# A mixture-of-experts block on one Trainium2 core: expert token blocks of 128 rows instead of 256

## The chip, the cores and the metric

The kernel runs on one core of one Trainium2 chip. The metric is the time of one execution on the device in microseconds (us). Where several runs were made their median is given. The engines are called as the profile calls them: PE (TensorE, matmuls), PEld (its weight loads, which overlap PE), DVE (VectorE), ACT (ScalarE), POOL (GpSimd) and SP (SyncE, which issues most DMAs). PEq or PEldq is the instruction sequencer of PE.

## The reference

The block adds a gated cross attention to the tokens, and then a gated mixture of experts. Two batches of 1024 tokens with 256 features attend to 77 context tokens with 16 heads; then each token goes through its two best of eight experts (256 to 1024 to 256 with gelu).

```python
def moe(x, gate_w, w1, w2):
    gate_probs = softmax(einsum('bnd,de->bne', x, gate_w), axis=-1)
    top_k_probs, top_k_idx = jax.lax.top_k(gate_probs, 2)
    top_k_weights = top_k_probs / sum(top_k_probs, axis=-1, keepdims=True)
    comb = sum(one_hot(top_k_idx, 8) * top_k_weights[..., None], axis=2)
    h = gelu(einsum('bnd,edf->benf', x, w1))
    expert_out = einsum('benf,efd->bend', h, w2)
    return einsum('bne,bend->bnd', comb, expert_out)

x = x + tanh(g_xattn[0]) * attention(layernorm(x), ctx_1024, mask, q_w, q_b, k_w, k_b, v_w, v_b)
x = x + tanh(g_ffn[0]) * moe(layernorm(x), gate_w, w1, w2)
```

Only the two chosen experts of a token have a weight other than zero in `comb`, so the kernel computes 2 x 2048 = 4096 token rows instead of eight experts for every token.

## The kernel before

The program of each engine is written out by hand in its own function, and the engines are joined by semaphores. There are three stages.

In the first stage the 2048 tokens pass in 16 tiles of 128 through the attention. At the same time the weights of the experts are loaded and split into a high and a low 16-bit half (`W`, scaled by 256), the router picks two experts per token, and POOL scatters each normalised token (256 values, again as a high and a low half, 1 KB a row) to the list of its expert in the DRAM array `token_rows`.

The second stage works on the experts in blocks of MB = 256 rows. How many rows an expert has is known only at run time, so the number of blocks is fixed at what is needed in the worst case, NB = 2 x 2048 / 256 + 8 - 1 = 23 (L49). DVE computes for each block its expert and its first row and puts both in the table `blk` (L1213 to L1245); blocks that are left over read rows of zeros. SP writes a block of zero rows behind each list (L359 to L362), so that a block may reach over the end of its list. For each block:

- SP reads the first row from `blk` into a register and loads the rows (`load_block`, L368), at most two blocks ahead.
- PE transposes them, four 128x128 tiles for each 128 rows (`load_x`, L858), and DVE copies the result to `xbT` (L1263).
- The up product (`up`, L869): PE reads the block's expert into a register (L871), and for each of 8 slices of 128 hidden features and each of two halves of the 256 inputs it multiplies three pairs of halves: high times high, high times low, low times high. The weights are the stationary operand, whose address depends on the register, and the token columns move. That is 48 matmuls of 256 columns. They go to NQ = 4 PSUM banks `hbank` (`pQ` and the three of `pS`), two slices of 128 hidden features in each.
- ACT takes the gelu of each bank (L680), and DVE splits the result into two halves, `hidS` (L1272, L1274).
- The down product (`down`, L886): the hidden values are stationary and the expert's weights move. For 8 slices, three pairs of halves and MH = 2 groups of 128 rows these are 48 matmuls of 256 columns, into one bank of `pP`.
- ACT copies that bank to SBUF (`y_copy`, L688) and SP stores it to `expert_out` (L378).

PE's order in the loop (L913) is: transposes of block j + 1, up product of block j, down product of block j - 1. So the gelu and the split of a block have the time of one up product. The loop body holds two blocks, and NB is odd in both versions, with three blocks ahead of the loop.

In the third stage POOL gathers the two output rows of each token from `expert_out`, DVE adds them with their weights to the token (L1294, L1297), and SP stores the result.

Of the kernel before, what the change touches and what calls it, by code (L numbers as in the profile page):

```python
# [6 lines left out]
F16 = mybir.dt.float16  # L7
BF16 = mybir.dt.bfloat16
I32 = mybir.dt.int32
ACT = mybir.ActivationFunctionType  # L10
ALU = mybir.AluOpType
AX = mybir.AxisListType

P = 128
MB = 256
EPS = 1e-5
WSCALE = 256.0
QSCALE = 16.0
# [4 lines left out]
def at(t, n=1):  # L23

    return bass.ds(t, n)

def flamingo_moe_block(nc, x, ctxT, mask, g_xattn, g_ffn, wqT, q_b, wkT, k_b, wvT, v_b, gate_w, w1, w2, out):
    B, L, D = x.shape
# [5 lines left out]
    KD = D // P  # L35
# [12 lines left out]
    PARTS = [(0, 0, 0, 0, 6), (1, 0, 0, 6, 2), (1, 2 * LK, 1, 0, 4), (2, 0, 1, 4, 4)]  # L48
    NB = 2 * B * L // MB + E - 1  # L49
    MH = MB // P  # L50
    QF = 512 // MB
    NQ = KF // QF
    CAP = B * L + MB
    DUMP = (E - 1) * CAP + B * L
    GT = UNROLL
# [4 lines left out]

    xs = nc.dram_tensor("token_rows", [E * CAP, 2 * D], F16).ap()
    ys = nc.dram_tensor("expert_out", [NB * MB, D], F32).ap()

    with ExitStack() as ctx:
        def sb(name, shape, dt):
            return ctx.enter_context(nc.sbuf_tensor(name, shape, dt))
# [4 lines left out]
        def sem(name):  # L71
            return ctx.enter_context(nc.semaphore(name))
# [17 lines left out]
        xn2 = sb("xn2", [P, GT, D], F32)  # L90
# [3 lines left out]
        lent = {"probT": [probT[:, :], 0],  # L94
                "prob": [prob[:, :, :].rearrange("p a b -> p (a b)"), 0]}

        def setup_view(n, where="probT"):
# [27 lines left out]
        bexp = setup_view(NB, "spare")[0:1, :]  # L125
        brow = setup_view(2 * NB, "spare")[0:1, :].rearrange("p (s j) -> p s j", s=2)

        hid = lent["prob"][0][:, 0:NQ * 512].rearrange("p (q n) -> p q n", q=NQ)
        hidS = kbd[:, :, :, :, :].rearrange("p b g s n -> p (b g s n)")[:, 0:NQ * 2 * 512].rearrange(
            "p (q s n) -> p q s n", q=NQ, s=2)  # L130
        xb = rows[:, :, :].rearrange("p (a h) d -> p a h d", a=2)
        xbT = probT[:, 0:2 * D * MH].bitcast(F16).rearrange("p (a s k n) -> p a s k n", a=2, s=2, k=KD)
        rows_late = probT[:, 0:GT * D].bitcast(F16).rearrange("p (t d) -> p t d", t=GT)
        yb = xn2[:, :, :].rearrange("p (a h) d -> p a h d", a=2)
        picks = spare.rearrange("p (t c d) -> p t c d", c=2, d=D)
        gate = sb("gate", [P, KD, E], F32)
        ident = sb("ident", [P, P], F32)
# [60 lines left out]
        hbank = [pQ, pS[:, 0, :], pS[:, 1, :], pS[:, 2, :]]  # L198
        ybank = [pP[:, 0, :], pP[:, 1, :]]
        tbank = [pT[:, :], pO[:, :]]  # L200
# [92 lines left out]
        def some(count):  # L293

            return not isinstance(count, int) or count > 0
# [30 lines left out]
        def _(sp):  # L326
# [79 lines left out]
        def _(pool):  # L406
# [155 lines left out]
        def _(act):  # L562
# [108 lines left out]

            attention_steps(act, step)

            def gelu(j):
                for q in range(NQ):
                    act.wait_ge(h_ps, j * NQ + q + 1)

                    if some(j * NQ + q + 1 - NQ):
                        act.wait_ge(h_lo, j * NQ + q + 1 - NQ)
                    act.activation(hid[:, q, :], hbank[q][:, 0:512], ACT.Gelu_apprx_tanh,  # L680
                                   scale=1.0 / WSCALE).then_inc(h_act, 1)

            def y_copy(j, a, i):
                act.wait_ge(h_used, (j + 1) * NQ)

                if some(i * 16):
                    act.wait_ge(y_out[a], i * 16)
                act.activation(yb[:, a, :, :].rearrange("p h d -> p (h d)"), ybank[a], ACT.Copy).then_inc(y_sb, 1)  # L688

            gelu(0)  # L690
            gelu(1)
            y_copy(0, 0, 0)
            gelu(2)
            y_copy(1, 1, 0)
            with act.Fori(0, (NB - 3) // 2) as i:
                for u in range(2):
                    gelu(i * 2 + u + 3)
                    y_copy(i * 2 + u + 2, u % 2, i + u // 2 + 1)
            y_copy(NB - 1, (NB - 1) % 2, (NB - 1) // 2)

# [2 lines left out]
        def _(pe):  # L703
# [165 lines left out]
            def up(j, a):  # L869

                pe.reg_load(ereg, blk[0:1, 0, at(j)])  # L871
                e = pe.snap(ereg, min_val=0, max_val=E - 1)
                pe.wait_ge(xbT_sb, j + 1)
                for q in range(NQ):

                    if some(j * NQ + q + 1 - NQ):
                        pe.wait_ge(h_act, j * NQ + q + 1 - NQ)
                    for f in range(QF * q, QF * (q + 1)):
                        dst = hbank[q][:, (f % QF) * MB:(f % QF + 1) * MB]
                        for n, (k, ws, xp) in enumerate([(k, ws, xp) for k in range(KD)  # L880
                                                         for ws, xp in ((0, 0), (0, 1), (1, 0))]):
                            mm = pe.matmul(dst, We[:, at(e), k, ws, f * P:(f + 1) * P].rearrange("p o n -> p (o n)"),  # L882
                                           xbT[:, a, xp, k, :], start=(n == 0), stop=(n == 3 * KD - 1))
                    mm.then_inc(h_ps, 1)

            def down(j, a):  # L886

                pe.reg_load(ereg, blk[0:1, 0, at(j)])
                e = pe.snap(ereg, min_val=0, max_val=E - 1)

                if some(j - 1):
                    pe.wait_ge(y_sb, j - 1)

                for q in range(NQ):
                    pe.wait_ge(h_lo, j * NQ + q + 1)
                    for f in range(QF * q, QF * (q + 1)):
                        for hp, ws in ((0, 0), (1, 0), (0, 1)):
                            for h in range(MH):
                                mm = pe.matmul(ybank[a][:, h * D:(h + 1) * D],  # L899
                                               hidS[:, q, hp, (f % QF) * MB + h * P:(f % QF) * MB + (h + 1) * P],  # L900
                                               We[:, at(e), 2 + f // (KF // 2), ws, f % (KF // 2) * D:(f % (KF // 2) + 1) * D
                                                  ].rearrange("p o n -> p (o n)"),
                                               start=(f + hp + ws + h == 0),
                                               stop=(f == KF - 1 and ws == 1 and h == MH - 1), skip_group_check=True)
                    mm.then_inc(h_used, 1)
# [19 lines left out]
        def _(dve):  # L925
# [332 lines left out]
            def xb_copy(j, a):  # L1258
                dve.wait_ge(xbT_ps, j + 1)

                if some(j * NQ - NQ):
                    dve.wait_ge(h_ps, j * NQ - NQ)
                dve.tensor_copy(xbT[:, a, :, :, :].rearrange("p s k n -> p (s k n)"),  # L1263
                                tbank[a].bitcast(F16)).then_inc(xbT_sb, 1)

            def split(j):
                for q in range(NQ):
                    dve.wait_ge(h_act, j * NQ + q + 1)

                    if some(j * NQ + q + 1 - NQ):  # L1270
                        dve.wait_ge(h_used, j * NQ + q + 1 - NQ)
                    dve.tensor_copy(hidS[:, q, 0, :], hid[:, q, :]).then_inc(h_hi, 1)  # L1272
                    dve.wait_ge(h_hi, j * NQ + q + 1)
                    dve.tensor_tensor(hidS[:, q, 1, :], hid[:, q, :], hidS[:, q, 0, :], ALU.subtract).then_inc(h_lo, 1)  # L1274

            xb_copy(0, 0)
            xb_copy(1, 1)
            split(0)
            xb_copy(2, 0)
            split(1)  # L1280
            with dve.Fori(0, (NB - 3) // 2) as i:
                for u in range(2):
                    xb_copy(i * 2 + u + 3, (u + 1) % 2)
                    split(i * 2 + u + 2)
            split(NB - 1)

            def combine(t, a, r, i):
# [50 lines left out]
```

## Time and profile before

| what | us |
|---|---|
| median of 3 timed runs | 556.84 |
| lowest and highest of them | 554.3, 557.69 |
| span of the profiled execution | 560.8 |
| PE busy in the profiled execution | 434.7 |
| DVE, ACT, POOL busy | 312.3, 190.9, 148.4 |

The profile is that of one execution, from its first to its last instruction. The page gives no other time for this execution, so its own time stands beside the median of the timed runs, which is 4.0 us lower than the span. A matmul's start is recorded and its end is modelled, so that the distance between starts tells what a matmul costs, and the duration that is listed (0.273 us for 256 columns) is longer, since matmuls overlap. Instructions of a sequencer (register operations, branches, loads of registers) are not counted as busy time of an engine; the view of a single line lists them.

### The profile page before, as it was taken

Reading aid. Unit: us, or ns where it says so; the run is one execution under the profiler, and the core shown is the slowest. Engines: PE = TensorE matmul, PEld = TensorE weight load, DVE = VectorE, ACT = ScalarE, POOL = GpSimd, SP = SyncE. Lnnn points to the kernel's source line nnn. Section 1 sums busy time; section 2 is a strip of 40 time slices with the busy share of each in tenths; the row PEclk is TensorE's granted clock in tenths of the full one; section 3 lists DMA queues with packets and bytes.
Section 4 is the critical chain, followed back from the end, with each engine's and each line's share of the span. In section 5 each row is a group of like instructions: output and inputs, shape, how many; then the busy total and the mean of one; then the engine's idle time right before and its main releaser. Section 6 shows DMA issues by size and latency. Waiting matters only on the chain.

```text
span 560.8 us, 11478 instructions
## 1 busy us (share of the span) xinstructions
PE 434.7 (78%) x3540; PEld 361.1 (64%) x3541; DVE 312.3 (56%) x691; ACT 190.9 (34%) x339; POOL 148.4 (26%) x185
## 2 busy tenths in 40 slices
PE   2359999995899996019999999999999999990000
PEld 2227767573777775018998898889889988880000
DVE  1674678988978887714543554455345435432322
ACT  2254567673755553103223222222322222220000
POOL 6552225433643564840000000000000000006761
PEclk9755579895955697559999999999999999995555
DMA  7999500000100010361111112111111211103542
GB/s 250 330 358 315 171 0 1 2 2 1 42 34 0 19 56 20 119 218 39 40 59 55 37 37 72 40 37 56 56 37 37 75 37 37 37 20 114 149 131 75
DMA packets 34801, 45.11 MB, mean 80 GB/s; under 512 B 3404, under 2 KB 30618, under 8 KB 34778
## 3 DMA queue, kind: packets, MB, share of 16 engines
q1 hardware_dynamic: 30776, 36.16, 19.4%
q0 software_dynamic: 3152, 8.65, 4.9%
q8 instruction: 12, 0.20, 0.1%
q10 hardware_dynamic: 850, 0.01, 0.1%
q14 instruction: 11, 0.09, 0.1%
HBM read 30.13 MB, written 14.68 MB: 80 GB/s over the span
## 4 chain that ended last, share of the span: by engine, by line
PE 62%; DVE 14%; issue 9%; POOL 5%; DMA 4%; SPq 3%; ACT 2%; DVEq 1%; another core or an unknown queue 0%; ACTq 0%; POOLq 0%
PE pP L899 21%; PE pS L882 16%; PE pQ L882 6%; PE pS L847 5%; PE pO L751 3%; POOL token_rows L488 3%; PE pP L742 2%; PE pS L844 2%; PE pQ L802 2%; SPq L399 2%; DVE mx L1117 1%; DMA prob<-in_v_b 1%; POOL W L549 1%; SPq L396 1%; PE pO L865 1%
## 5 line engine op out<-in xcount | busy, mean ns | idle before, releaser
L899 PE MATMUL pP<-W,kbd 128*128 x1104 | 124.1, 273 | 0.0
L899 PEld LDWEIGHTS pP<-W,kbd 128*128 128x128 f16 x1104 | 108.0, 98 | 12.5
L1272 DVE CAST kbd<-prob 128x512 f16<-128x512 f32 x92 | 39.3, 427 | 126.7 <-PE pP L899 124.1
L549 POOL DMA_INDIRECT W<-expert_out,csloti x32 | 31.0, 968 | 272.5 <-DMA expert_out<-xn 262.0
L882 PE MATMUL pS<-probT,W 128*128 128x256 f16 x828 | 94.1, 273 | 0.0
L882 PEld LDWEIGHTS pS<-probT,W 128*128 x828 | 81.0, 98 | 9.4
L511 POOL TENSOR_TENSOR W<-W 128x1024 f16<-128x1024 f32 (+1 forms) x20 | 46.7, 2341 | 100.4 <-ACT W L655 100.0
L1274 DVE TENSOR_TENSOR kbd<-prob,kbd 128x512 f16<-128x512 f32 x92 | 63.7, 692 | 3.2
L680 ACT ACTIVATE prob<-pS 128x512 f32<-128x512 f32 x69 | 41.2, 597 | 47.6 <-PE pS L882 47.6
L688 ACT ACTIVATE xn<-pP 128x512 f32<-128x512 f32 x23 | 13.7, 597 | 107.6 <-PE pP L899 107.6
L847 PE MATMUL pS<-kbd,qT 128*128 128x462 f16 (+3 forms) x192 | 50.1, 386 | 0.0
L751 PE MATMUL pO<-vbd,probT 128*128 128x51 f32 (+3 forms) x320 | 48.0, 306 | 2.4 <-ACT probT L593 2.2
L751 PEld LDWEIGHTS pO<-vbd,probT 128*128 128x128 f32 (+1 forms) x320 | 46.9, 228 | 4.7 <-issue 4.5
L593 ACT ACTIVATE probT<-pP 128x512 f32<-128x512 f32 (+1 forms) x48 | 22.6, 490 | 56.2 <-PE pP L742 53.5
L882 PE MATMUL pQ<-probT,W 128*128 128x256 f16 x276 | 34.8, 277 | 0.0
L601 ACT ACTIVATE W<-W 128x1024 f16<-128x1024 f32 (+1 forms) x32 | 32.0, 1049 | 4.8 <-POOL W L511 4.7
L742 PE MATMUL pP<-ident,prob 128*128 128x128 f32 (+1 forms) x160 | 30.9, 341 | 0.9 <-ACT prob L640 0.9
L680 ACT ACTIVATE prob<-pQ 128x512 f32<-128x512 f32 x23 | 13.7, 597 | 52.4 <-PE pQ L882 52.4
L802 PE MATMUL pQ<-xnT,wqs 128*128 128x128 f16 x192 | 17.9, 261 | 17.5 <-DVE xnT L1133 16.8
L1294 DVE SCALAR_TENSOR_TENSOR xn<-W,comb,X 128x256 f32<-128x256 f32 x16 | 7.7, 484 | 41.4 <-DMA W<-expert_out,csloti 25.3
L882 PEld LDWEIGHTS pQ<-probT,W 128*128 x276 | 26.6, 100 | 3.1
L847 PEld LDWEIGHTS pS<-kbd,qT 128*128 128x128 f16 x192 | 15.7, 112 | 18.9 <-issue 12.0
(160 smaller groups left out, 535.2 us busy)
## 6 DMA issues: line engine op xcount, KB each, us to landing
W<-in_w SPq DMA_DIRECT2D x16, 1024.0 KB, 5.9
rows<-token_rows SPq DMA_DIRECT2D x23, 256.0 KB, 2.7
expert_out<-xn SPq DMA_DIRECT2D x23, 256.0 KB, 2.2
X<-in_x SPq DMA_DIRECT2D x4, 512.0 KB, 9.1
token_rows<-W SPq DMA_DIRECT2D x8, 256.0 KB
out<-qT SPq DMA_DIRECT2D x16, 128.0 KB
W<-expert_out,csloti POOLq DMA_INDIRECT x32
token_rows<-rows,sloti POOLq DMA_INDIRECT x24
```

Source lines behind the costliest of these rows:

```text
L511: pool.tensor_tensor(W[:, at(t * 2 + c), 1, :].rearrange("p o f -> p (o f)"), Wf[:, at(t * 2 + c + 2), :].rearrange("p o f -> p (o f)"), W ...
L549: pool.indirect_dma_start(out=picks[:, a, c, :], out_offset=None, in_=ys[:, :], in_offset=bass.IndirectOffsetOnAxis(ap=csloti[:, c, t:t + ...
L601: act.activation(W[:, at(s * 2 + c), 0, :].rearrange("p o f -> p (o f)"), Wf[:, at(s * 2 + c + 2), :].rearrange("p o f -> p (o f)"), ACT.C ...
L680: act.activation(hid[:, q, :], hbank[q][:, 0:512], ACT.Gelu_apprx_tanh, scale=1.0 / WSCALE).then_inc(h_act, 1)
L742: mm = pe.transpose(pP[0:n, r % 2, (c - 4 * r) * P:(c - 4 * r + 1) * P], prob[:, ap, c * P:c * P + n], ident[:, :])
L751: mm = pe.matmul(pO[:, head0[c] * VW:(head0[c] + CH) * VW], probT[0:n, c * P:(c + 1) * P], vbd[0:n, at(b), c, :].rearrange("p o n -> p (o ...
L802: mm = pe.matmul(pQ[:, g * P:(g + 1) * P], wqs[:, ws, k, g * P:(g + 1) * P], xnT[:, a, xp, k, :], start=(n == 0), stop=(n == 3 * KD - 1))
L847: mm = pe.matmul(dst, qT[:, a, qs, g, :], kbd[:, at(b), g, ks, h0 * LK:(h0 + nh) * LK].rearrange("p o n -> p (o n)"), start=False, stop=(q ...
L882: mm = pe.matmul(dst, We[:, at(e), k, ws, f * P:(f + 1) * P].rearrange("p o n -> p (o n)"), xbT[:, a, xp, k, :], start=(n == 0), stop=(n = ...
L899: mm = pe.matmul(ybank[a][:, h * D:(h + 1) * D], hidS[:, q, hp, (f % QF) * MB + h * P:(f % QF) * MB + (h + 1) * P], We[:, at(e), 2 + f // ...
L1272: dve.tensor_copy(hidS[:, q, 0, :], hid[:, q, :]).then_inc(h_hi, 1)
L1274: dve.tensor_tensor(hidS[:, q, 1, :], hid[:, q, :], hidS[:, q, 0, :], ALU.subtract).then_inc(h_lo, 1)
```

## The change

MB becomes 128, with all that follows from it: 4096 / 128 + 7 = 39 blocks, one group of 128 rows in each (MH = 1), four slices of 128 hidden features in a bank (QF = 4) and two banks for a block (NQ = 2). The four PSUM banks and the buffers `hid` and `hidS` now hold two blocks (NS = 2 x NQ = 4), and the functions pick theirs by the block's parity `a`. All transfers and copies of a block are half as long.

```diff
@@ sizes
-MB = 256
+MB = 128
...
     NQ = KF // QF
+    NS = 2 * NQ
...
-        hid = lent["prob"][0][:, 0:NQ * 512].rearrange("p (q n) -> p q n", q=NQ)
+        hid = lent["prob"][0][:, 0:NS * 512].rearrange("p (q n) -> p q n", q=NS)
...
-        xb = rows[:, :, :].rearrange("p (a h) d -> p a h d", a=2)
+        xb = rows[:, 0:2 * MH, :].rearrange("p (a h) d -> p a h d", a=2)
...
-        yb = xn2[:, :, :].rearrange("p (a h) d -> p a h d", a=2)
+        yb = xn2[:, 0:2 * MH, :].rearrange("p (a h) d -> p a h d", a=2)
@@ ACT
-            def gelu(j):
+            def gelu(j, a):
                 for q in range(NQ):
                     act.wait_ge(h_ps, j * NQ + q + 1)
...
-                    if some(j * NQ + q + 1 - NQ):
-                        act.wait_ge(h_lo, j * NQ + q + 1 - NQ)
-                    act.activation(hid[:, q, :], hbank[q][:, 0:512], ACT.Gelu_apprx_tanh,
+                    if some(j * NQ + q + 1 - NS):
+                        act.wait_ge(h_lo, j * NQ + q + 1 - NS)
+                    act.activation(hid[:, a * NQ + q, :], hbank[a * NQ + q][:, 0:512], ACT.Gelu_apprx_tanh,
                                    scale=1.0 / WSCALE).then_inc(h_act, 1)
...
-                act.activation(yb[:, a, :, :].rearrange("p h d -> p (h d)"), ybank[a], ACT.Copy).then_inc(y_sb, 1)
+                act.activation(yb[:, a, :, :].rearrange("p h d -> p (h d)"), ybank[a][:, 0:MH * D], ACT.Copy).then_inc(y_sb, 1)
@@ PE, up
-                    if some(j * NQ + q + 1 - NQ):
-                        pe.wait_ge(h_act, j * NQ + q + 1 - NQ)
+                    if some(j * NQ + q + 1 - NS):
+                        pe.wait_ge(h_act, j * NQ + q + 1 - NS)
                     for f in range(QF * q, QF * (q + 1)):
-                        dst = hbank[q][:, (f % QF) * MB:(f % QF + 1) * MB]
+                        dst = hbank[a * NQ + q][:, (f % QF) * MB:(f % QF + 1) * MB]
@@ PE, down
-                                               hidS[:, q, hp, (f % QF) * MB + h * P:(f % QF) * MB + (h + 1) * P],
+                                               hidS[:, a * NQ + q, hp, (f % QF) * MB + h * P:(f % QF) * MB + (h + 1) * P],
@@ DVE
-                                tbank[a].bitcast(F16)).then_inc(xbT_sb, 1)
+                                tbank[a].bitcast(F16)[:, 0:2 * KD * MB]).then_inc(xbT_sb, 1)
...
-                    if some(j * NQ + q + 1 - NQ):
-                        dve.wait_ge(h_used, j * NQ + q + 1 - NQ)
-                    dve.tensor_copy(hidS[:, q, 0, :], hid[:, q, :]).then_inc(h_hi, 1)
+                    if some(j * NQ + q + 1 - NS):
+                        dve.wait_ge(h_used, j * NQ + q + 1 - NS)
+                    n = a * NQ + q
+                    dve.tensor_copy(hidS[:, n, 0, :], hid[:, n, :]).then_inc(h_hi, 1)
```

On PE, at the start of the second block's up product ahead of the loop, the order before has the 8 transposes of the next block (L865), the load of the block's expert number (L871), and then register operations (ISA), each followed by two matmuls or by one:

```order
L865 MATMUL pT<-ident16,rows 128x128 x8
L871 TENSOR_LOAD blk
L882 ISA
L882 MATMUL pQ<-probT,W 128x256 x2
L882 ISA
L882 MATMUL pQ<-probT,W 128x256
```

The same place in the order of the changed kernel, whose lines there are one further down:

```order
L866 MATMUL pT<-ident16,rows 128x128 x4
L872 TENSOR_LOAD blk
L883 ISA
L883 MATMUL pS<-probT,W 128x128 x2
L883 ISA
L883 MATMUL pS<-probT,W 128x128
```

The pattern from the TENSOR_LOAD on is the same, 32 register operations and 48 matmuls to the end of the up product, in matmuls of half the columns; the transposes are half as many, and the second block writes other banks than the first (`pS` instead of `pQ`).

On PE, at the start of the first down product, the order before has the load of the expert number and register operations that are followed by four matmuls or by two:

```order
L888 TENSOR_LOAD blk
L899 ISA
L899 MATMUL pP<-W,kbd 128x256 x4
L899 ISA
L899 MATMUL pP<-W,kbd 128x256 x2
```

The same place in the changed kernel:

```order
L889 TENSOR_LOAD blk
L900 ISA
L900 MATMUL pP<-W,kbd 128x256 x2
L900 ISA
L900 MATMUL pP<-W,kbd 128x256
```

The 16 register operations of a down product stay, with half the matmuls behind each, of the same size as before.

## Rows read from the trace of the kernel before

**Rows 1.** Stretches: length; busy PE, PEld, DVE, ACT, POOL; PEclk; DMA share, GB/s.

```profile
250.25:503.80 253.55, 253.33 (x2392) 227.38 (x2392) 117.79 (x207) 68.06 (x114) 0.00 (x0) 0.99 0.14 45
```

**Rows 2.** Chain of waits, one block in the loop: start us, us, what.

```profile
302.29 0.45 PE pT L865 x8
302.74 1.31 PE pQ L882 x12
304.05 3.93 PE pS L882 x36
307.98 5.24 PE pP L899 x48
...
313.67 1.31 PE pQ L882 x12
```

**Rows 3.** List of waits, 285 to 485 us: total us, times, longest us.

```profile
DVE kbd L1272 <- PE pP L899: 106.8, 73, 5.2
```

**Rows 4.** Timeline of PE, one block's transposes and the up product behind them.

```profile
258.42 0.61 PE L865 MATMUL pT<-ident,rows 128*128 128x128 f16 x8
258.87 1.47 PE L882 MATMUL pQ<-probT,W 128*128 128x256 f16 x12
```

**Rows 5.** Timeline of PE, query matmuls of one attention tile at full clock.

```profile
195.37 0.84 PE L802 MATMUL pQ<-xnT,wqs 128*128 128x128 f16 x12
196.04 0.45 PE L829 MATMUL pS<-gate,xn2T 128*128 128x8 f32 x3
```

**Rows 6.** Single lines, one up product: duration ns min/median/max, first and last start us.

```profile
L871 PEldq TENSOR_LOAD <-blk x1: 300/300/300, 301.2 to 301.2; - x1
...
L877 PEldq ALU_OP  x3: 32/32/32, 301.6 to 303.8; - x3
...
L882 PEldq FUSED_REGOPS  x32: 46/46/51, 301.7 to 305.8; - x32
...
L888 PEldq TENSOR_LOAD <-blk x1: 311/311/311, 306.0 to 306.0; - x1
```

**Rows 7.** Single line L882, the start of the stage, 252.0 to 253.3 us.

```profile
L882 PEldq FUSED_REGOPS  x10: 46/46/46, 252.1 to 253.3; - x10
...
L882 PE MATMUL pQ<-probT,W x5: 421/421/421, 252.3 to 253.1; 128*128 128x256 f16 x5
```

**Rows 8.** Single line L899, one down product whole, and another's first 0.7 us.

```profile
L899 PEldq FUSED_REGOPS  x16: 46/46/60, 306.5 to 310.9; - x16
...
L899 PEldq FUSED_REGOPS  x4: 46/46/60, 317.5 to 317.9; - x4
```

**Rows 9.** Single lines, from a down product's end to the next up product.

```profile
L913 PEldq ALU_OP  x1: 32/32/32, 311.1 to 311.1; - x1
...
L871 PEldq TENSOR_LOAD <-blk x1: 299/299/299, 312.1 to 312.1; - x1
```

**Rows 10.** Costliest groups of the page: busy us, mean ns of one, idle before, releaser.

```profile
L1272 DVE CAST kbd<-prob 128x512 f16<-128x512 f32 x92 | 39.3, 427 | 126.7 <-PE pP L899 124.1
...
L1274 DVE TENSOR_TENSOR kbd<-prob,kbd 128x512 f16<-128x512 f32 x92 | 63.7, 692 | 3.2
L680 ACT ACTIVATE prob<-pS 128x512 f32<-128x512 f32 x69 | 41.2, 597 | 47.6 <-PE pS L882 47.6
L688 ACT ACTIVATE xn<-pP 128x512 f32<-128x512 f32 x23 | 13.7, 597 | 107.6 <-PE pP L899 107.6
```

**Rows 11.** Chain of waits, the two ends of the expert stage.

```profile
248.38 3.01 DMA rows<-token_rows
...
504.47 2.13 DMA expert_out<-xn
```

**Rows 12.** Table by stretches, the start of the stage and two of the attention.

```profile
252.00:253.30 1.30, 1.30 (x10) 1.02 (x8) 0.75 (x2) 0.00 (x0) 0.00 (x0) 0.50 0.14 39
76.70:107.40 30.70, 28.27 (x243) 22.40 (x241) 25.97 (x57) 25.28 (x47) 10.78 (x8) 1.00 0.00 1
103.90:107.40 3.50, 2.39 (x28) 2.25 (x27) 3.33 (x8) 3.36 (x6) 0.14 (x1) 0.99 0.03 7
```

More of the change, by code:

```diff
@@ L126, in flamingo_moe_block @@
         brow = setup_view(2 * NB, "spare")[0:1, :].rearrange("p (s j) -> p s j", s=2)
-        hid = lent["prob"][0][:, 0:NQ * 512].rearrange("p (q n) -> p q n", q=NQ)
-        hidS = kbd[:, :, :, :, :].rearrange("p b g s n -> p (b g s n)")[:, 0:NQ * 2 * 512].rearrange(
-            "p (q s n) -> p q s n", q=NQ, s=2)
-        xb = rows[:, :, :].rearrange("p (a h) d -> p a h d", a=2)
+        hid = lent["prob"][0][:, 0:NS * 512].rearrange("p (q n) -> p q n", q=NS)
+        hidS = kbd[:, :, :, :, :].rearrange("p b g s n -> p (b g s n)")[:, 0:NS * 2 * 512].rearrange(
+            "p (q s n) -> p q s n", q=NS, s=2)
+        xb = rows[:, 0:2 * MH, :].rearrange("p (a h) d -> p a h d", a=2)
         xbT = probT[:, 0:2 * D * MH].bitcast(F16).rearrange("p (a s k n) -> p a s k n", a=2, s=2, k=KD)
         rows_late = probT[:, 0:GT * D].bitcast(F16).rearrange("p (t d) -> p t d", t=GT)
-        yb = xn2[:, :, :].rearrange("p (a h) d -> p a h d", a=2)
+        yb = xn2[:, 0:2 * MH, :].rearrange("p (a h) d -> p a h d", a=2)
         picks = spare.rearrange("p (t c d) -> p t c d", c=2, d=D)
@@ L687, in y_copy @@
                     act.wait_ge(y_out[a], i * 16)
-                act.activation(yb[:, a, :, :].rearrange("p h d -> p (h d)"), ybank[a], ACT.Copy).then_inc(y_sb, 1)
-            gelu(0)
-            gelu(1)
+                act.activation(yb[:, a, :, :].rearrange("p h d -> p (h d)"), ybank[a][:, 0:MH * D], ACT.Copy).then_inc(y_sb, 1)
+            gelu(0, 0)
+            gelu(1, 1)
             y_copy(0, 0, 0)
-            gelu(2)
+            gelu(2, 0)
             y_copy(1, 1, 0)
@@ L696, in _ @@
                 for u in range(2):
-                    gelu(i * 2 + u + 3)
+                    gelu(i * 2 + u + 3, (u + 1) % 2)
                     y_copy(i * 2 + u + 2, u % 2, i + u // 2 + 1)
@@ L1263, in xb_copy, with split @@
                 dve.tensor_copy(xbT[:, a, :, :, :].rearrange("p s k n -> p (s k n)"),
-                                tbank[a].bitcast(F16)).then_inc(xbT_sb, 1)
-            def split(j):
+                                tbank[a].bitcast(F16)[:, 0:2 * KD * MB]).then_inc(xbT_sb, 1)
+            def split(j, a):
                 for q in range(NQ):
                     dve.wait_ge(h_act, j * NQ + q + 1)
-                    if some(j * NQ + q + 1 - NQ):
-                        dve.wait_ge(h_used, j * NQ + q + 1 - NQ)
-                    dve.tensor_copy(hidS[:, q, 0, :], hid[:, q, :]).then_inc(h_hi, 1)
+                    if some(j * NQ + q + 1 - NS):
+                        dve.wait_ge(h_used, j * NQ + q + 1 - NS)
+                    n = a * NQ + q
+                    dve.tensor_copy(hidS[:, n, 0, :], hid[:, n, :]).then_inc(h_hi, 1)
                     dve.wait_ge(h_hi, j * NQ + q + 1)
-                    dve.tensor_tensor(hidS[:, q, 1, :], hid[:, q, :], hidS[:, q, 0, :], ALU.subtract).then_inc(h_lo, 1)
+                    dve.tensor_tensor(hidS[:, n, 1, :], hid[:, n, :], hidS[:, n, 0, :], ALU.subtract).then_inc(h_lo, 1)
             xb_copy(0, 0)
             xb_copy(1, 1)
-            split(0)
+            split(0, 0)
             xb_copy(2, 0)
-            split(1)
+            split(1, 1)
             with dve.Fori(0, (NB - 3) // 2) as i:
@@ L1283, in _ @@
                     xb_copy(i * 2 + u + 3, (u + 1) % 2)
-                    split(i * 2 + u + 2)
-            split(NB - 1)
+                    split(i * 2 + u + 2, u % 2)
+            split(NB - 1, (NB - 1) % 2)
             def combine(t, a, r, i):
```

## The prediction

> **What bounds the kernel now.** I started from the page: its 40 slices show TensorE (PE) full from the middle of the span on, and idle at its end. The table by stretches gives that stage in numbers: from 250.25 to 503.80 us, 253.55 us long, PE is busy for 253.33 us with 2392 matmuls, at a granted clock of 0.99 [rows 1]. This is the expert stage, and 23 blocks of 104 matmuls (8 transposes, 48 up, 48 down) are those 2392. The chain of waits then shows what one block is: 0.45 us of transposes, 1.31 + 3.93 us for the up product, 5.24 us for the down product, and the next up begins 10.93 us after the last one (302.74 to 313.67) with nothing between [rows 2]. 48 matmuls of 256 columns in 5.24 us are 0.109 us each. The list of waits turns the question round: in the steady part DVE waits for PE's down product for 106.8 us [rows 3], and PE for nobody. So PE's array sets this stage today, and the stage is 45% of the span of 560.8 us.
>
> A busy array is fed by a queue, and the last view I read is that of the single lines in one block: beside the matmuls it lists what PE's own sequencer (PEldq) issues. The weights of a block are picked by an expert number that is read at run time, so each new weight address takes a register operation ahead of its matmuls. One up product has 32 of them, one down product 16. This view is the one that decides the forecast.
>
> **The change part by part.** *Columns.* A block now has 4 transposes, 48 up matmuls of 128 columns and 24 down matmuls of 256. 39 blocks carry 39 x 128 = 4992 rows instead of 23 x 256 = 5888, 15% fewer. The price of a 128-column matmul is in the trace: 8 transposes start at 258.42 and the up product behind them at 258.87, 0.45/8 = 0.056 us each [rows 4]; and 12 query matmuls of 128 columns, each with its own weight load and no register operation, go from 195.37 to the next group at 196.04, 0.67/12 = 0.056 us [rows 5]. The array thus needs 4 x 0.056 + 48 x 0.056 + 24 x 0.109 = 0.22 + 2.69 + 2.62 = 5.53 us a block, and 39 x 5.53 = 216 us for the stage, against 253.5 now.
>
> [...]
>
> *Register operations.* The order shows that the up product keeps its 32 register operations per block though its matmuls are half as long, and the down product keeps 16 for 24 matmuls. So this work goes from 23 x 48 = 1104 to 39 x 48 = 1872 operations. What one costs: in one up product the 32 start between 301.7 and 305.8 us, 4.1/31 = 0.13 us apart with three waits among them [rows 6]. [...] The array needs 1.5 x 0.109 = 0.164 us for the matmuls behind one operation, so the operations run ahead of it. [...] In the down product the first four start 0.4/3 = 0.13 us apart though 2 or 4 matmuls follow each, and then the 16 stretch over 306.5 to 310.9 us, 0.29 us each: there the queue is full and the array sets the pace [rows 8]. [...]
>
> *The sequencer's time for a block.* Today, from the load of the expert number for an up product (301.2) to that for the down product (306.0) it is 4.8 us, of which some 0.5 us is the load (0.300) and what stands before the first operation at 301.7 [rows 6]. The change takes out two of the three waits in between (quarters of a block become halves); at about 0.1 us each this leaves 4.6. The down product takes 0.5 us from 306.0 to 306.5, then 16 x 0.13 = 2.1 with its waits, 2.6 in all [rows 6, 8]. Between a down product and the next up product lie two waits, the transposes and in every second block the loop's branch: today 1.0 us, from the loop's first instruction at 311.1 to the load at 312.1, with 8 transposes and a queue that is full [rows 9]. Unhindered, with 4 transposes, it must be less; the bounds are 0.3 and 1.0, and I take 0.6. Sum: 4.6 + 2.6 + 0.6 = 7.8 us a block. Today's sum by the same rows, 4.8 + 2.9 + 0.8 = 8.5, lies 2.4 us under the array's 10.93, which is why nobody sees it. After the change the array needs 5.53 and the sequencer 7.8: the sequencer becomes the bound. 39 x 7.8 = 304 us, 51 us more than 253.5.
>
> *Banks kept for two blocks.* Four PSUM banks now hold two blocks instead of one, so the up product waits for the gelu of two blocks back, done long before. ACT has 2 x 0.597 us of gelu and a copy of at most 0.597 a block, DVE 2 x (0.427 + 0.692) and one copy of the transposes, both under 3.1 us of 7.8 [rows 10]. Neither is the bound, and nothing is gained, since PE waits for neither today.
>
> *Transfers.* Blocks of 128 KB instead of 256 KB are loaded two blocks ahead; a landing of 3.01 us lies well inside 7.8 [rows 11]. On the path are only the first load (3.01 us) and the last store (2.13 us) plus the copy of 0.597 us ahead of it; smaller tiles may save 1.2 us in all, an estimate between 0 and 3. The eight zero-row transfers and the longer block table lie beside POOL's scatter of the last tokens, which ends later in the chain.
>
> *Sum.* 560.8 - 253.5 + 304.2 - 1.2 = 610.3 us of profiled span. The median of the timed runs, 556.84, is 4.0 under the profiled span, and no other time of the profiled execution is given; the same distance gives 606 us. Bounds from the block's sum: 7.3 us (4.5 + 2.5 + 0.3) gives 587, and 8.3 (4.7 + 2.6 + 1.0) gives 626.
>
> **The rivals.** *The array stays the bound (faster).* If register operations and matmuls overlap so that the sequencer keeps ahead, the stage takes 216 us and the kernel 560.8 - 253.5 + 216 - 1.2 - 4 = 518. For it: PE never waits today, and the queue fills even in the up product. Against it: the queue fills there only because each operation's matmuls take 0.164 us, and they will take 1.5 x 0.056 = 0.084. It decides from a price under about 0.083 us per operation, where the sequencer's block comes to 5.5.
>
> *The price is somewhat lower in timed runs.* The 0.13 us comes from an execution that was recorded. At 0.103 us the sequencer's block is 6.5 us and nothing changes; prices of 0.09 to 0.12 give 531 to 588. Against it: the timed runs lie only 4.0 us under the recorded span, and the step does not grow when more matmuls, which are recorded too, follow an operation.
>
> [...]
>
> *The clock falls.* PE will idle nearly a third of the stage in gaps of a tenth of a microsecond. At the half clock of the stage's start (0.2 us per 256 columns [rows 7]) the array would need 24 x 0.2 + 52 x 0.1 = 10 us a block; a quarter of the blocks there adds 21 us, 627. In the attention stage the clock stayed at full through 30.7 us with PE busy for 28.27, and then fell at the end of a stretch busy for only 2.39 of 3.50 us [rows 12]; but at half clock the array would be busy throughout again, as it was at the start of this stage when the clock rose. So I hold it unlikely.
>
> **How the numbers follow.** Sequencer as the bound at 7.3 to 8.3 us: 0.70, 606 us (587 to 626). Array as the bound: 0.13, 518. A lower price: 0.10, 531 to 588, a third of it faster, a fifth the same. The slow pair: 0.03, 569. The clock: 0.04, 627 and more. A measurement of this kernel tells about 1% (5.6 us) from no change. Faster: 0.13 + 0.03 = 0.16; same 0.02; slower 0.82. The range leaves out the first rival and the lower part of the second (0.16) and a little above: 562 to 630.
>
> **What would show it.** Right: in the profile after, the register operations of an up product start 0.13 us apart and its matmuls go in pairs with gaps, some 4.1 us for 48; up starts follow every 7.8 us; PE's idle time in the stage is put down to issue, not to ACT, DVE or a DMA; the clock stays at full; the stage is about 304 us. Wrong: up products of 2.7 us and blocks of 5.5 us (the array), a step well under 0.13 us, PE waiting for xbT, the splits or a load (a dependency that I counted as covered), or a granted clock of half in the stage.

## The result, and the profile after

| what | before, us | after, us |
|---|---|---|
| median of 4 timed runs | 557.27 | 608.37 |
| lowest and highest | 554.3, 566.89 | 603.57, 621.89 |
| span of the profiled execution | 560.8 | 601.8 |

The changed kernel takes 1.097 times as long, with a 95% interval of 1.082 to 1.113; that ratio is taken from the fast runs of both kernels alone, as some executions of each take longer (up to 566.89 us before and 621.89 after), while the medians in the table are of all runs. The forecast was 606 us, in a range of 562 to 630.

The table by stretches of the profiled execution after, cut at the first transposes and at the end of the last down product, with the columns of [rows 1]; the first line is the expert stage, the second the rest of the span, in which the outputs are gathered:

```profile
240.73:552.69 311.96, 285.18 (x2964) 230.42 (x2964) 103.77 (x195) 61.13 (x116) 0.00 (x0) 0.99 0.10 32
552.69:601.80 49.11, 0.00 (x0) 0.00 (x0) 15.65 (x32) 0.38 (x1) 30.95 (x32) 0.53 0.45 131
```

The expert stage grew from 253.55 us [rows 1] to 311.96, by 58.4. The other two stretches hardly belong to the change: the attention ended 9.5 us earlier than in the execution before (240.73 and 250.25), and the last stretch took 49.11 us instead of 57.00 (503.80 to 560.80). These add up to the 41.0 us between the spans. The second is looked at with the anchor of the forecast, the first in the last section. So the stage is the thing to read, and the chain of waits gives its blocks, in the form of [rows 2]:

```profile
303.31 2.15 PE pQ L883 x24
305.47 2.12 PE pS L883 x24
307.59 0.56 issue
308.15 2.79 PE pP L900 x24
310.94 0.22 PE pT L866 x4
311.17 4.29 PE pS L883 x48
315.45 0.46 issue
315.91 2.79 PE pP L900 x24
318.70 0.22 PE pO L866 x4
318.92 0.34 issue
319.27 0.23 PE pQ L883
```

Three things are to be seen. Up products start 7.86 and 8.10 us apart (303.31, 311.17, 319.27), 7.98 on the mean; the whole stage, with its ends, is 311.96/39 = 8.00 us a block. The gaps ahead of the products are put down to issue, that is, to nothing that an engine or a transfer did. And the up product itself, 48 matmuls of 128 columns, takes 4.29 us, 0.089 each and not 0.056, yet the chain books all of it as PE. One of these matmuls is listed with a duration of 0.227 us (the median in the single lines below), and one starts every 0.089 us, so the listed durations overlap and show no gap. PE's busy share of 0.91 in the stage (285.18 of 311.96) is made of these durations. It does not tell how long the array had work: run e1 below has the same matmuls, and a block there takes 5.52 us and not 7.98.

The single lines of the same block, as in [rows 6] and [rows 8], show who sets the pace:

```profile
L872 PEldq TENSOR_LOAD <-blk x1: 310/310/310, 302.6 to 302.6; - x1
...
L883 PEldq FUSED_REGOPS  x32: 46/46/51, 303.2 to 307.3; - x32
...
L883 PE MATMUL pQ<-probT,W x24: 219/227/228, 303.3 to 305.2; 128*128 128x128 f16 x24
...
L889 PEldq TENSOR_LOAD <-blk x1: 301/301/301, 307.5 to 307.5; - x1
...
L900 PEldq FUSED_REGOPS  x16: 46/46/60, 308.0 to 310.0; - x16
```

The 32 register operations of the up product again stand 4.1/31 = 0.13 us apart, with matmuls of half the columns. The 16 of the down product, which stretched over 4.4 us before [rows 8], now take 2.0 us, the same 0.13. The starts of the matmuls show how far the sequencer is ahead. In the kernel before, at its first instruction behind the down product of [rows 8] (311.11 us), 17 of the 48 matmuls had not started yet; in the changed kernel, at 310.17 us, it is 5 of 24. I read the 17 as a full queue, and the 5 as one that is not full any more.

The starts of the single matmuls in the trace agree. In the up product that begins at 311.16 us they follow each other after 0.06, 0.06 and 0.12 us, over and over. Of three steps two are thus at the pace that the array held in [rows 4, 5], and the third is as long as that from one register operation to the next.

The list of waits from 285 to 545 us, with the columns of [rows 3], has the gaps of PE in the stage:

```profile
ACT xn L689 <- PE pP L900: 87.0, 33, 2.7
...
PE pP L900 <- issue: 16.5, 32, 0.6
...
PE pQ L883 <- issue: 6.0, 16, 0.4
```

ACT still waits for PE, and PE waits for its own issue and for no engine or transfer.

### The profile page after: what moved, and what is told of

It is laid out like the page before. It is cut to its first block, busy times and chain, and to the rows that moved or that the text cites. A ratio compares the mean times of both kernels' runs of the same rounds, so it can differ in the third digit from the quotient of the medians.

```text
span 601.8 us, 13739 instructions
## 1 busy us (share of the span) xinstructions
PE 450.2 (75%) x4112; PEld 352.1 (59%) x4113; DVE 299.5 (50%) x679; ACT 182.8 (30%) x341; POOL 148.2 (25%) x185
## 4 chain that ended last, share of the span: by engine, by line
PE 60%; DVE 13%; issue 12%; POOL 8%; DMA 3%; ACT 2%; SPq 0%; DVEq 0%; POOLq 0%; ACTq 0%
PE pS L883 20%; PE pP L900 18%; PE pQ L883 7%; POOL W L550 5%; PE pS L848 4%; POOL token_rows L489 2%; PE pP L743 2%; PE pS L845 2%; PE pQ L803 2%; DVE mx L1118 2%; PE pO L752 1%; DMA prob<-in_v_b 1%; DVE xn L1067 1%; DVE kbd L1077 1%; PE pO L866 1%
## 5 line engine op out<-in xcount | busy, mean ns | idle before, releaser
L883 PE MATMUL pS<-probT,W 128*128 128x128 f16 x1392 | 123.8, 225 | 0.4 <-issue 0.2
L900 PE MATMUL pP<-W,kbd 128*128 x936 | 108.8, 273 | 19.4 <-issue 19.4
L883 PEld LDWEIGHTS pS<-probT,W 128*128 x1392 | 97.0, 97 | 27.5 <-issue 4.3
L900 PEld LDWEIGHTS pP<-W,kbd 128*128 128x128 f16 x936 | 88.0, 98 | 34.7 <-issue 24.6
L1276 DVE TENSOR_TENSOR kbd<-prob,kbd 128x512 f16<-128x512 f32 x78 | 54.0, 692 | 2.7
L883 PE MATMUL pQ<-probT,W 128*128 128x128 f16 x480 | 43.5, 229 | 6.8 <-issue 6.6
L689 ACT ACTIVATE xn<-pP 128x256 f32<-128x256 f32 x39 | 14.9, 383 | 102.3 <-PE pP L900 102.3
L883 PEld LDWEIGHTS pQ<-probT,W 128*128 x480 | 34.3, 99 | 16.9 <-issue 10.5
L1264 DVE COPY probT<-pT 128x512 f16<-128x512 f16 x20 | 8.5, 424 | 44.4 <-PE pT L866 44.4
L803 PEld LDWEIGHTS pQ<-xnT,wqs 128*128 128x128 f16 x192 | 13.6, 113 | 26.7 <-issue 17.2
```

Of the source, the lines that this page charges most:

```text
L803: mm = pe.matmul(pQ[:, g * P:(g + 1) * P], wqs[:, ws, k, g * P:(g + 1) * P], xnT[:, a, xp, k, :], start=(n == 0), stop=(n == 3 * KD - 1))
L900: mm = pe.matmul(ybank[a][:, h * D:(h + 1) * D], hidS[:, a * NQ + q, hp, (f % QF) * MB + h * P:(f % QF) * MB + (h + 1) * P], We[:, at(e), ...
L1276: dve.tensor_tensor(hidS[:, n, 1, :], hid[:, n, :], hidS[:, n, 0, :], ALU.subtract).then_inc(h_lo, 1)
```

## The experiments

Two theories were set against each other. The sequencer theory is that of the forecast: 48 register operations for weight addresses, 0.124 us apart, and the loads and waits between them set the time of a block. The short-matmul theory takes the 0.089 us at its word: a stream of 128-column matmuls, each with its weight load, cannot go faster. Both theories agree on the transposes and on the down product.

| run | time, us (runs) | block, us |
|---|---|---|
| changed kernel | 608.37 (4) | 7.98 |
| e1, fixed expert in both products | 518.41 (1) | 5.52 |
| e2, fixed expert in the up product | 510.44 (1) | 5.52 |
| e3, fixed expert in the down product | 547.95 (1) | 6.2 |
| e4, order of the pairs only | 623.19 (1) | 7.98 |
| f4, 16 more register operations in up | 709.49 (1) | 10.5 |
| h1, one load and two waits fewer | 596.7 (1) | 7.6 |
| h2, and a wide down product | 556.08 (6) | 6.4 |
| h3, and PE in straight line | 559.89 (6) | 6.4 |
| g1, branch to one of eight copies | 1001.87 (4) | 18 |
| kernel before | 557.27 (4) | 10.93 |
| f5, before with fixed expert | 555.82 (1) | 10.92 |
| f6, before with more register operations | 600.27 (1) | 13.2 |

The block's time is the distance between the transposes of successive blocks in the chain of waits, or its mean over the stage. It is the better number, since single times move by 10 to 20 us with the attention stage.

**No register operations (e1, e2, e3).** The weight address is a constant, in both products or in one. What the register takes in instructions is in the traces. In the changed kernel PE has 1248 FUSED_REGOPS at L883 and 624 at L900, 32 and 16 for each of 39 blocks, and 39 TENSOR_LOADs of `blk` at L872 and 39 at L889. In e1, with constant addresses, it has none of them; in e2 it has the 624 and the 39 of the down product, in e3 the 1248 and the 39 of the up product. So where the expert is not used, the load of its number goes with the register operations.

```diff
-                e = pe.snap(ereg, min_val=0, max_val=E - 1)
+                e = 0
```

> The changed kernel with the weights of expert 0 for every block, so that neither product needs a register operation for its weight addresses; the load of the expert number stays. It leaves out the choice of the expert, so every block is multiplied with the same weights. Sequencer theory (48 register operations a block, 0.124 us apart, pace the stage): without them the array is the bound again, 48 x 0.056 + 24 x 0.109 + 4 x 0.056 = 5.5 us a block instead of the 7.97 in the changed kernel's trace, a stage of 216 us instead of 311, and a time of 608 - 95 = 513 us. Short-matmul theory (48 up matmuls take the 4.29 us of the trace, 0.089 us each, because a stream of short matmuls with a weight load each can't go faster): the up product stays at 4.3 us, a block at 52 x 0.089 + 2.6 = 7.2 us or more, and the time at 580 us or more.

> The changed kernel with the weights of expert 0 in the up product alone; the down product still picks its expert. It leaves out the choice of the expert in the up product. Sequencer theory: 32 of 48 register operations go, the sequencer's block falls from 7.97 to 7.97 - 32 x 0.124 = 4.0 us, under the array's 5.5, so the array is the bound: stage 216 us, time about 513 us. Short-matmul theory: the up product stays at 4.3 us, time 580 us or more.

> The changed kernel with the weights of expert 0 in the down product alone. It leaves out the choice of the expert in the down product. Sequencer theory: 16 of 48 register operations go, 7.97 - 16 x 0.124 = 5.99 us a block, still above the array's 5.5, so the sequencer stays the bound: stage 39 x 5.99 = 234 us, time 608 - 78 = 530 us. Short-matmul theory: the down product's matmuls have 256 columns and are not slowed by their weight loads, so nothing but small gaps goes: 590 to 608 us.

The load of the number does not stay in e1, as its expectation had it; e2 keeps it in the down product and gives the same block. The chain of waits of e1:

```profile
304.65 0.22 PE pO L866 x4
304.87 1.34 PE pQ L883 x24
306.21 1.34 PE pS L883 x24
307.55 2.62 PE pP L900 x24
310.17 0.22 PE pT L866 x4
310.39 2.68 PE pS L883 x48
313.07 2.62 PE pP L900 x24
```

The same 48 matmuls with the same 48 weight loads take 2.68 us, 0.056 each, with no gap, and a block 5.52 us; the forecast's sum for the array was 5.53. This decides against the short-matmul theory: e1's streams of 48 pairs run at 0.056 us a pair. With e1 at 518 and e2 at 510 us the sequencer theory's 513 holds.

In e3 it held less well: 6.2 us a block and not 5.99, which is over the array's 5.52 and over what its sequencer has left to do (5.99 less the load of the number that went too, 0.36, is some 5.6). Its chain of waits shows the shape:

```profile
302.56 1.34 PE pQ L883 x24
303.90 2.04 PE pS L883 x24
305.94 2.79 PE pP L900 x24
308.73 0.22 PE pT L866 x4
308.95 3.15 PE pS L883 x48
312.10 2.68 PE pP L900 x24
```

The second half of one up product goes at the register operations' pace (24 in 2.04 us) and the first half at the array's (24 in 1.34), and the down product behind it at the array's. The single lines of e3 show the sequencer standing between the two products, first for the hidden values' threshold (L896), then at the next block's first instruction (L861), 0.6 us later:

```profile
L896 PEldq ALU_OP  x1: 32/32/32, 306.0 to 306.0; - x1
...
L861 PEldq FUSED_REGOPS  x1: 42/42/42, 306.6 to 306.6; - x1
```

Only down matmuls without register operations lie between them, and at 306.6 us 17 of the product's 24 had not started yet. In the kernel before, where the operations of a down product are held to the array's pace [rows 8], it is 17 behind each down product of the loop. So I read this stand, too, as a full queue. A block is then not the larger of two sums: while the array is the slower one the sequencer gets ahead by these 17 matmuls, and in the next product it is the slower one itself. That reading fits the rows; no run varied the depth of the queue.

**More register operations (f4, f6).** A second register with the same expert number gives some of the matmuls an address of their own:

```diff
+                pe.reg_load(ereg2, blk[0:1, 0, at(j)])
+                e2 = pe.snap(ereg2, min_val=0, max_val=E - 1)
...
-                            mm = pe.matmul(dst, We[:, at(e), k, ws, f * P:(f + 1) * P].rearrange("p o n -> p (o n)"),
+                            mm = pe.matmul(dst, We[:, at(e2 if xp else e), k, ws, f * P:(f + 1) * P].rearrange("p o n -> p (o n)"),
```

> The changed kernel with 48 register operations in an up product instead of 32: the expert number is read into a second register as well, and the matmuls that take the low half of the tokens take their weight address from that one. The matmuls, their order, their sizes and their weight loads stay as they are. Sequencer theory: 16 x 0.124 us, and one more load of a register (0.36 us from its start to the next instruction), are 2.3 us a block, 10.3 us instead of 7.97: a stage of 402 us instead of 311, a time of 608 + 91 = 699 us. Short-matmul theory, which two runs with fixed weights already speak against: the same matmuls take the same time, 608 us, with at most the second load on top (14 us).

> The kernel before with 48 register operations in an up product instead of 32 and 32 in a down product instead of 16, by a second register with the expert number, which is read once more in each product. The matmuls stay as they are. Sequencer theory: 32 x 0.124 us and two loads of 0.36 us are 4.7 us on top of 8.45, 13.1 us a block, over the array's 10.93: the kernel with blocks of 256 rows becomes bound by its sequencer too, a stage of 23 x 13.1 = 302 us instead of 253, a time of 557 + 49 = 606 us. Short-matmul theory: nothing changes, 557 us.

The first run meant for this, e4, had another edit than its expectation states: it only exchanged the order of the three pairs within a slice, `((0, 0), (1, 0), (0, 1))`, and kept 32 register operations (4.1 us for 32 in its trace, too). It is told here as what it was, a run with nothing changed that matters: the block stayed at 7.98 us, and its time of 623.19 comes from an expert stage that began at 260 us instead of 241. Its miss (699 us expected) says nothing of either theory.

> The changed kernel with 48 register operations in an up product instead of 32: the expert number is read into a second register as well, and the matmuls with the low half of the tokens take their weight address from that one. The matmuls, their sizes, their order and their weight loads stay the same. Sequencer theory: 16 x 0.124 us and one more load of a register (0.36 us from its start to the next instruction) are 2.3 us a block, 10.3 instead of 7.97: stage 402 us instead of 311, time 608 + 91 = 699 us. Short-matmul theory: the same matmuls take the same time, 608 us, with at most the second load on top (14 us).

In f4 the chain of waits has 48 up matmuls of 128 columns at 6.30 us, 0.131 each, and blocks of 10.23 us (299.59 to 309.82), 10.5 on the mean with the loop's branch; 10.3 was expected:

```profile
299.59 0.22 PE pT L867 x4
299.81 0.46 issue
300.27 6.30 PE pS L886 x48
306.57 0.46 issue
307.03 2.79 PE pP L903 x24
309.82 0.24 PE pO L867 x4
```

The same matmuls on the same operands thus took 2.68, 4.29 or 6.30 us with 0, 32 or 48 register operations. And the kernel before, whose trace shows PE full, is only 2.4 us a block away from the same bound: with 32 more operations, f6, its blocks take 13.2 us on the mean (13.1 expected) and its chain shows issue where there was none in [rows 2]:

```profile
305.29 0.45 PE pT L866 x8
305.74 1.47 PE pQ L885 x12
307.21 4.78 PE pS L885 x36
311.99 0.86 issue
312.84 5.44 PE pP L904 x48
318.28 0.45 PE pO L866 x8
```

**The kernel before without them (f5).** The counter-check: `e = 0` in both products of the kernel before.

> The kernel before with the weights of expert 0 for every block, which leaves out the choice of the expert: no register operation for a weight address is left. Sequencer theory: blocks of 256 rows are bound by the array, whose 10.93 us a block lie over the sequencer's 8.5, so nothing changes: a stage of 253 us, a time of 557 us within the spread of its attention stage (554 to 567). If register operations cost the array something directly, with blocks of any size, the time falls by some per cent.

555.82 us and 10.92 us a block. Blocks of 256 rows do not pay for their register operations at all; blocks of 128 rows without them would be 5.52 x 39 = 215 us against 253.

**Ways to keep the small blocks (h1, h2, h3, g1).** In h1 the down product uses the register that the block's up product loaded, and each product waits once. In h2 the down product also multiplies the high half of the hidden values with both halves of the weights at once:

```diff
-                        for hp, ws in ((0, 0), (1, 0), (0, 1)):
-                            for h in range(MH):
-                                mm = pe.matmul(ybank[a][:, h * D:(h + 1) * D],
...
+                        for hp, s in ((0, 2), (1, 1)):
+                            mm = pe.matmul(ybank[a][:, 0:s * D],
```

> The changed kernel, with all its results, in which the down product takes the expert number from the register that the same block's up product had loaded (one register for even and one for odd blocks), and each product waits once for both banks of its block instead of once for each. The matmuls and the 48 register operations for weight addresses stay. Sequencer theory: a load of 0.36 us from its start to the next instruction goes, and two instructions ahead of waits at about 0.1 us: 7.4 us a block instead of 7.97, a stage of 287 us instead of 311, a time of 608 - 24 = 584 us. If the array's stream of short matmuls were the bound, nothing would change.

> The same as the run before it, and in the down product the high half of the hidden values meets the high and the low half of the weights in one matmul of 512 columns, into two halves of a PSUM bank, which ACT and DVE add up afterwards: 16 matmuls and 8 register operations a block instead of 24 and 16, with the same number of columns. Sequencer theory: another 8 x 0.124 = 1.0 us a block goes, 6.4 us, still over the array's 5.53: a stage of 249 us, a time of 608 - 62 = 546 us, 1 to 2% under the kernel before (555). If the array were the bound, the time would stay at that of the run before it, since the columns are the same.

h1 took 0.4 us off a block (7.6; 7.4 expected), and its single time of 596.7 us stands for little. h2 took another 1.1 us off (6.4, as expected) and comes out level with the kernel before: 0.994, with an interval of 0.984 to 1.005; its expected 546 us was missed. The number of columns is the same as in the changed kernel; that 52 us go with eight register operations, eight matmul instructions, two waits and one load fewer a block is again the sequencer's doing. In h2's trace it stands nowhere between one instruction and the next, as it did in e3.

In h3 PE's loop is written out, so that its branch and the arithmetic for thresholds go.

> The same as the run before it (wide down product, one load, fewer waits), with PE's loop over the blocks written out: 39 blocks in straight line on PE alone, so that the loop's branch and the register arithmetic for waits and for the address of the expert number go, while the 40 register operations a block for weight addresses stay. Sequencer theory: the run before has 6.44 us a block, of which the loop's two blocks differ by 0.41 us (its branch, 0.2 us a block) and some five instructions of 0.1 us compute thresholds: 5.7 us a block, just over the array's 5.53; a stage of 222 us instead of 254 and a time of 524 us, 5 to 6% under the kernel before. If straight-line code of this length can't be fetched at this pace (the branch run stalled 2 to 3 us at each jump to code that was not there), the block stays over 6.4 us and the time at 555 us or more.

This one missed: 559.89 us, 1.011 times the kernel before (1.002 to 1.021), with 6.4 us a block instead of 5.7. The chain of waits of h3:

```profile
302.02 1.34 PE pQ L883 x24
303.36 1.81 PE pS L883 x24
305.17 0.10 issue
305.27 2.77 PE pP L898 x16
308.05 0.22 PE pT L867 x4
```

It looks like e3, half an up product at the array's pace and half at the register operations', but a full queue was not what held the sequencer here. If each of its steps took its shortest time, its block would be 5.8 us, close to the sum, and 6.2 in h2; the steps that take longer add 0.56 us a block in h3 and 0.26 in h2. Of that, 0.2 us lie ahead of the load of the expert number, where it stood for up to 1.3 us and went on with only 6 to 13 matmuls not yet started, and not 17. The core moved 0.57 MB of instructions instead of the 0.18 of h2. So fetching the written-out code may be the cause, as the second case of the expectation had it, but no run shows it.

In g1 PE branches by the expert number to one of eight copies of each product with constant addresses.

> The changed kernel, with all its results, in which PE branches by the expert number to one of eight copies of each product, whose weight addresses are constants: three compare-and-branch instructions and up to three jumps to the end for each product, in place of its 32 or 16 register operations. Sequencer theory: the loop's own branch takes 0.27 us from its start to the next instruction, so that six branches and jumps are about 1.6 us a product; with the load of the expert number (0.36) and the waits that is some 2.5 us a product and 5 us a block beside the issue of the matmuls, which f1-like runs with fixed weights show to be cheap; near the array's 5.53 us a block. So 5.5 to 6.5 us a block, a stage of 216 to 254 us and a time of 513 to 552 us, at best 8% under the kernel before. If each branch must fetch its code and costs a microsecond or more, the block takes over 8 us and the time is over 610 us.

It took 1001.87 us, 1.82 times the kernel before. The single line of its branches over some 14 us, which is less than one block (the three durations are the shortest, the median and the longest, in ns), and then the page's row of instruction transfers (count, MB, share):

```profile
L864 PEldq COMPARE_BRANCH  x8: 65/946/3253, 404.5 to 418.7; - x8
```

```profile
q8 instruction: 227, 3.72, 1.7%
```

Four of the eight branches take 0.07 to 0.08 us and four 1.8 to 3.3, against 0.215 for the loop's branch in the changed kernel, and the core moved 3.72 MB of instructions where the kernel before moved 0.20. That fits the expectation's second case, in which a branch must fetch its code, though no view shows a branch waiting for such a transfer. All 270 branches of this line add up to 312.8 us, 8.0 of the 18 us a block. The clock is a second part: the granted clock was 0.69 over this expert stage, and the 24 down matmuls at 417.45 us took 4.61 us, at a granted clock of 0.59, instead of 2.62. The rest was not divided up.

## Why the prediction was right

- *The array's need.* 5.53 us a block was the sum; e1 and e2 measured 5.52, with 2.68 us for the up product (2.69), 2.62 for the down product (2.62) and 0.22 for the transposes (0.22).
- *The price of a register operation, 0.13 us.* Right: 0.13 in the changed kernel's single lines, and 0.131 us per matmul in f4, where each has an operation of its own. The start of the stage before agrees: at a granted clock of 0.50 the matmul starts are 0.2 us apart, and the ten operations there still 1.2/9 = 0.13 [rows 7, 12].
- *The sequencer as the bound, 7.8 us a block.* Right in kind, 0.18 us too low in size. From load to load the up product takes 4.8 to 4.9 us in the changed kernel (302.6 to 307.5), not 4.6. I took 0.2 us off for two of the three instructions that compute thresholds [rows 6]; the changed kernel has two in an up product (L878), so only one went. The down product came to 2.7 us instead of 2.6; what lies between the products to 0.3 and 0.7 us (310.2 to 310.5, 317.9 to 318.6) instead of 0.6. Over 39 blocks and the ends the stage was 312 us, 8 more than the 304 of the sum. The 2.9 and 0.8 in today's sum of 8.5 were taken from no row, but f6 bears the sum out: its blocks took 13.2 us, with some 4.7 us of instructions added by its expectation's count.
- *The edges, 1.2 us.* Loads of rows land in 2.0 us and stores in 1.7 on the page (2.7 and 2.2 before), and the last copy is 0.38 us instead of 0.60. Right in size, and nothing beside the rest.
- *The anchor, 4.0 us under the profiled span.* Right by luck. The execution profiled before had a last stretch of 57.00 us; in the traces of the changed kernel and of the experiments it is 49 to 51. So the 4.0 us were the tail of that one execution and not a constant distance: after the change the profiled span is 601.8, 1.8 us under that execution's time of 603.57.
- *The sum.* That 606 came within 2.4 us of 608.37 is in part luck too. The stage grew by 58.4 us and not by 50.7, while the median grew by only 51.1. In the profiled execution after, the attention, which the change does not touch, ended 9.5 us earlier than in the one before; how much of the difference it makes in the other runs is not shown.
- *Banks for two blocks and transfers.* Right: PE waits for neither in the list of waits.
- *The rivals.* The array as the bound at 518 us is what e1 measured when the register operations were taken away, so the time was right and the condition not met. A lower price in timed runs did not show: the recorded execution is itself one of the four timed ones, and the fastest of them. No run shows the price behind the slow pair's 569 us: a weight load with its matmul of 128 columns took 0.056 us in the streams of 48 of e1 and e2 (2.68 us each). The clock stayed at 0.99 in the stage, though the array had work for only 5.52 of 7.98 us. But this rival is not remote: in f4, where the array had work for 5.5 of 10.5 us, the granted clock was 0.93 over the stage (248.77 to 658.37 us), and four of its down products took 4.46 us, at 0.62, instead of 2.79. What lowered the clock there is not shown.
- *What I said would show.* Gaps between pairs of matmuls inside the up product do not appear as idle time in the views, because the listed durations of 0.227 us cover them; only the gaps at the products' heads are put down to issue. They do stand in the starts of the single matmuls (0.06, 0.06, 0.12 us). The up product took 4.29 us, against some 4.1 forecast. The pace of the register operations was the row that decided.

## What to carry to other kernels

Ask of a matmul stream not only what the array needs but what its sequencer must issue: where addresses depended on registers, the number of address computations was the price here, and halving the tile halved the array's time per address in the up product (0.164 to 0.084 us) while the price stayed at 0.13. A full PE in the profile (253.33 of 253.55 us before [rows 1]) did not say by how much the array was the slower of the two; the single-line view of the register operations told the distance, 2.4 us of 10.9. And where sequencer and array took turns as the slower one, as in e3, a block took longer than either sum (6.2 us against 5.5 and some 5.6); that the sequencer stood when it was 17 matmuls ahead would explain it.

## What the runs showed of the hardware that was not expected

- Two more matmuls behind a register operation cost PE's sequencer next to nothing here: the step is 0.13 us with one, two or four behind it (f4 has one, the changed kernel's products two and one, the down product of [rows 8] four and two). In these rows the price is that of the operation, not of the instructions it serves.
- Branches among eight copies of a product held PE's sequencer for 1.8 to 3.3 us in four of the eight cases shown and for up to 4.5 us in the whole stage, and a block took 18 us with constant weight addresses, more than with all the register operations of f4 (10.5).
- The attention stage, whose instructions did not change, ended at 250.25 us before, at 240.73 after and at some 260 in e4. The table by stretches shows the granted clock of the stage beside it, 0.71 before and 0.77 after (and 0.67 in e4, from 0 to 260.12 us):

```profile
0.00:250.25 250.25, 181.32 (x1148) 133.76 (x1150) 179.06 (x452) 122.21 (x224) 117.39 (x153) 0.71 0.32 108
```

```profile
0.00:240.73 240.73, 165.06 (x1148) 121.66 (x1150) 180.04 (x452) 121.30 (x224) 117.28 (x153) 0.77 0.31 107
```

  So 19 us between executions (240.73 to 260.12) go with a granted clock of 0.77 to 0.67 in that stage, which is a third of the effect measured here; that the clock is their whole cause is not shown. It was lower at other places in each execution, 0.50 from 22.0 to 76.6 us before and from 22.7 to 50.0 and again from 60.2 to 70.5 after; why was not tried.
